# Gather indices copied eight groups ahead, used rows awaited by GpSimd, addresses taken ahead of waits in the last stage

**Trace summary.** One profiled execution on the slowest core, in us unless ns is written; L12 is line 12 of the kernel. 1 busy time (PEld: TensorE's weight loads), 2 busy tenths in 40 slices (PEclk: granted clock), 3 DMA queues, 4 the chain that ended last, 5 costly groups with the idle time before them and its releaser, 6 DMA issues.

```text
span 10336.8 us, 139844 instructions
## 1 busy us (share of the span) xinstructions
PE 6776.3 (66%) x29613; PEld 5097.9 (49%) x29614; DVE 5057.0 (49%) x16299; ACT 1338.3 (13%) x4061; POOL 7179.4 (69%) x7578
## 2 busy tenths in 40 slices
PE   4666666666666666666666666777777777667665
PEld 3444444444444444434444444666666666666665
DVE  3333333343333333433333333766777676777777
ACT  0000000010000000000000000222222222344445
POOL 6777777757777777577777777577777777444443
PEclk5555555565555555555555555888888888777777
DMA  3222222222222222222222222566666666333333
GB/s 86 53 53 53 53 53 53 53 65 53 53 53 53 53 53 53 70 53 53 53 53 53 53 53 51 162 172 172 174 173 174 172 174 171 111 111 112 113 111 111
DMA packets 935452, 929.28 MB, mean 90 GB/s; under 512 B 254994, under 2 KB 745243, under 8 KB 935382
## 3 DMA queue, kind: packets, MB, share of 16 engines
q0 software_dynamic: 240448, 548.24, 20.2%
q1 hardware_dynamic: 629540, 264.34, 9.2%
q10 hardware_dynamic: 65426, 116.27, 4.2%
HBM read 782.72 MB, written 143.75 MB: 90 GB/s over the span
## 4 chain that ended last, share of the span: by engine, by line
POOL 53%; issue 29%; DVE 7%; DMA 5%; DVEq 2%; PE 2%; ACT 1%; POOLq 0%; SPq 0%; ACTq 0%
POOL rows L612 52%; DVE agg L1210 3%; DVE big L1428 2%; DMA rows<-table_p,idx_now 2%; DMA idx_now<-src_t 2%; PE psum L1047 1%; DVEq L383 1%; DMA big<-lo_rows 1%; DVEq L1210 1%; PE psum L929 1%; POOLq L617 0%; DVEq L1428 0%; ACT hot L817 0%; DMA table_g<-work 0%; ACT work L846 0%
## 5 line engine op out<-in xcount | busy, mean ns | idle before, releaser
L916 PE MATMUL psum<-rows,hot 128*128 128x128 f32 x9984 | 3905.7, 495 | 2350.1 <-DMA rows<-table_g,idx_now 1573.8
L916 PEld LDWEIGHTS psum<-rows,hot 128*128 128x128 f32 x9984 | 2501.0, 311 | 3754.7 <-issue 1720.2
L612 POOL DMA_INDIRECT rows<-table_g,idx_now x3328 | 3143.5, 945 | 1136.5 <-issue 1013.5
L1221 DVE TENSOR_TENSOR agg<-agg,psum 128x128 f32 x4992 | 1433.7, 287 | 4057.9 <-PE psum L916 3523.3
L612 POOL DMA_INDIRECT rows<-table_p,idx_now x1664 | 1713.5, 1030 | 518.7 <-issue 479.5
L612 POOL DMA_INDIRECT rows<-in_x,idx_now x1664 | 1572.2, 945 | 507.1 <-issue 507.1
L654 POOL TENSOR_SCALAR hot<-iota_f,big 128x128 f32<-128x128 f32 x832 | 677.5, 824 | 805.6 <-DVE big L1437 805.6
L1017 PE MATMUL psum<-rows,ident 128*128 128x129 f32 x3328 | 840.2, 341 | 553.2 <-DMA rows<-table_p,idx_now 544.6
L1047 PE MATMUL psum<-rows,hot 128*128 128x128 f32 x3328 | 722.5, 380 | 450.5 <-DVE agg L1210 399.2
L1017 PEld LDWEIGHTS psum<-rows,ident 128*128 128x128 f32 x3328 | 622.6, 233 | 682.5 <-issue 405.4
L1047 PEld LDWEIGHTS psum<-rows,hot 128*128 128x128 f32 x3328 | 614.4, 270 | 537.6 <-ACT hot L817 286.1
(11 more groups left out here) (149 smaller groups left out, 4019.5 us busy)
## 6 DMA issues: line engine op xcount, KB each, us to landing
x_of<-rows SPq DMA_DIRECT2D x416, 256.0 KB
rows<-x_of SPq DMA_DIRECT2D x416, 256.0 KB, 3.1
rows<-table_g,idx_now POOLq DMA_INDIRECT x3328, 2.5
work<-rel_rows ACTq DMA_DIRECT2D x208, 256.0 KB, 3.8
big<-lo_rows ACTq DMA_DIRECT2D x208, 256.0 KB, 3.5
rows<-in_x,idx_now POOLq DMA_INDIRECT x1664, 2.5
rows<-table_p,idx_now POOLq DMA_INDIRECT x1664, 3.0
idx_now<-src_t SPq DMA_DIRECT2D x832, 4.0 KB
```

The costliest lines, as they stand in the source:

```text
L612: pool.indirect_dma_start(out=slots[:, j, 0:wide], out_offset=None, in_=table, in_offset=bass.IndirectOffsetOnAxis(ap=idx_now[:, j:j + 1], ...
L916: ins = pe.matmul(ps[t % HALF][:, 0:D], hot[:, t % HALF, :], row_of(t, D), start=True, stop=True)
L1221: dve.tensor_tensor(to, to, ps[j][:, 0:D], ALU.add).then_inc(added[j], 1)
```

**Old kernel.**

- median of three runs: 10350.73 us
- the profiled execution, its own time / span of the trace: 10338.56 us / 10336.8 us
- busy TensorE / VectorE / ScalarE / GpSimd: 6776.3 / 5057.0 / 1338.3 / 7179.4 us
- granted TensorE clock, mean share of full speed: 0.624
- the chain that ended last: GpSimd / issue / VectorE / DMA: 53% / 29% / 7% / 5%

**Reference program.**

```python
def _L0_gnn_ref(h, src, dst, W1, b1, W2, b2, eps):
    for l in range(W1.shape[0]):                      # 3 layers
        agg = segment_sum(h[src], dst, num_segments=n)
        z = (1.0 + eps[l]) * h + agg
        h = maximum(z @ W1[l] + b1[l], 0.0) @ W2[l] + b2[l]
    return h

def _L1_gnn_ref(h, w, a, src, dst):
    hij = concatenate([h[src], h[dst]], axis=-1)
    exp_e = exp(leaky_relu(hij @ w, 0.2) @ a)
    att = exp_e / segment_sum(exp_e, src, num_segments=N)[src]
    return segment_sum(h[src] * att, dst, num_segments=N)

x = layernorm(x + _L0_gnn_ref(x, ...))
x = layernorm(x + _L1_gnn_ref(x, ...))
```

**Modification.**

`idx_now` grows from 16 to 64 columns, and eight semaphores instead of two tell that a group's copy has landed. SyncE copies a group's indices as soon as the group eight before has been used. In the layer sums GpSimd waits itself, before every four gathers, for `rows_used`; in the attention pass it still waits for `free`. In VectorE's additions, and for one operand of the weights, the address is worked out (`lower_ap`) before the waits; in the last pass the copy of `rel_both` goes ahead of the lookup's wait, window numbers are loaded 16 at a time instead of 8, and the additions wait for four products at a time instead of two.

```diff
+AHEAD = 8
+LAP = AHEAD * HALF
+LAPS = T // LAP
...
-        idx_now = sb("idx_now", [P, TPI], i32)
+        idx_now = sb("idx_now", [P, LAP], i32)
...
-        staged = sems("staged", 2)
+        staged = sems("staged", AHEAD)
...
-        USED = HALF
+        USED = TPI
...
+        def laps(no, lap):
+
+            return 16 * (no * LAPS + lap + 1)
...
+            def stage(lane, group):
+
+                sp.dma_start(idx_now[:, lane * HALF:(lane + 1) * HALF], src_t[:, ds(group * HALF, HALF)]).then_inc(staged[lane], 16)
...
+            def stage_ahead(no):
+
+                with sp.Fori(0, LAPS - 1) as i:
+                    for lane in range(AHEAD):
+                        sp.wait_ge(rows_used, USED + no * T + i * LAP + (lane + 1) * HALF)
+                        stage(lane, (i + 1) * AHEAD + lane)
+                for lane in range(AHEAD):
+                    sp.wait_ge(rows_used, USED + no * T + (LAPS - 1) * LAP + (lane + 1) * HALF)
+                    stage(lane, lane)
...
-                pool.wait_ge(staged[h], gathers(no, turn))
-                if no == LAYER_A:
-                    pool.wait_ge(free, 2 * turn + h + 1)
-                stand_alone(pool)
-                for j in range(h * HALF, (h + 1) * HALF):
-                    pool.indirect_dma_start(out=slots[:, j, 0:wide], out_offset=None, in_=table,
-                                            in_offset=bass.IndirectOffsetOnAxis(ap=idx_now[:, j:j + 1], axis=0)) \
-                        .then_inc(row_in[j], 16)
+            def gather(lane, j, table, wide):
+
+                slot = (lane * HALF + j) % TPI
+                at = lane * HALF + j
+                pool.indirect_dma_start(out=slots[:, slot, 0:wide], out_offset=None, in_=table,
+                                        in_offset=bass.IndirectOffsetOnAxis(ap=idx_now[:, at:at + 1], axis=0)) \
+                    .then_inc(row_in[slot], 16)
 
             def gather_rows(no, table, wide):
-                with pool.Fori(0, TURNS) as i:
-                    for h in range(2):
-                        gather_half(no, i, h, table, wide)
+                with pool.Fori(0, LAPS) as i:
+                    for lane in range(AHEAD):
+                        pool.wait_ge(staged[lane], laps(no, i))
+                        if no == LAYER_A:
+                            pool.wait_ge(free, i * AHEAD + lane + 1)
+                            stand_alone(pool)
+                        for j in range(HALF):
+                            if no != LAYER_A and j % QUAD == 0:
+                                pool.wait_ge(rows_used, USED - TPI + no * T + i * LAP + lane * HALF + j + QUAD)
+                                stand_alone(pool)
+                            gather(lane, j, table, wide)
...
+            def sums_of(window):
+
+                to = agg[:, ds(window * D, D)]
+                dve.lower_ap(to)
+                return to
+
             def add_tile(t, window, sums, summed):
 
+                to = sums_of(window)
                 if summed:
                     dve.wait_ge(rows_used, USED + LAYER_B * T + t + summed)
                 dve.wait_ge(bank_free, HALF + t)
-                to = agg[:, ds(window * D, D)]
                 dve.tensor_tensor(to, to, sums, ALU.add).then_inc(bank_free, 1)
...
             def weights_of(s, group, lap, more):
 
+                here = slice(s * HALF, (s + 1) * HALF)
+                dve.wait_ge(hot_act, len(HOT_ACT) * (group + 1))
+                dve.wait_ge(hot_pool, len(HOT_POOL) * (group + 1))
+                dve.tensor_copy(rel_2[:, :, here], rel_both[:, :, ds(group * HALF, HALF)])
                 dve.wait_ge(looked_up, group + 1)
...
                 own.add(ins)
+                given = exp_both[:, :, ds(TPI + group * HALF, HALF)]
+                dve.lower_ap(given)
                 own.wait()
-
-                dve.wait_ge(hot_act, len(HOT_ACT) * (group + 1))
-                dve.wait_ge(hot_pool, len(HOT_POOL) * (group + 1))
-                here = slice(s * HALF, (s + 1) * HALF)
-                dve.tensor_copy(rel_2[:, :, here], rel_both[:, :, ds(group * HALF, HALF)])
                 dve.tensor_tensor(weight_2[:, :, here], rden_e[:, here].rearrange("p (o t) -> p o t", o=1).to_broadcast([P, 2, HALF]),
-                                  exp_both[:, :, ds(TPI + group * HALF, HALF)], ALU.mult).then_inc(weight_ready, 1)
+                                  given, ALU.mult).then_inc(weight_ready, 1)
 
-            def add_half(turn, h):
+            def add_half(turn, h, windows):
                 group = 2 * turn + h
-                windows = load_windows(group * HALF, DVE_E)
                 for j in range(HALF):
-                    add_tile(group * HALF + j, windows[j], ps[j // 2][:, (j % 2) * D:(j % 2 + 1) * D], 2 - 2 * (j % 2))
+                    add_tile(group * HALF + j, windows[h * HALF + j], ps[j // 2][:, (j % 2) * D:(j % 2 + 1) * D],
+                             0 if j % QUAD else QUAD)
+
+            def turn_windows(turn):
+                return load_windows(turn * TPI, DVE_E, TPI)
...
                 for h in range(2):
                     weights_of(1 - h, 2 * i + h + 1, i + h, True)
                     hot_lo(1 - h, 2 * i + h + 3, i + 1 + h)
-                    add_half(i, h)
+                    if h == 0:
+                        windows = turn_windows(i)
+                    add_half(i, h, windows)
```

More of the change, by code:

```diff
@@ L58 @@
 LO_HOTS = 2
+AHEAD = 8
+LAP = AHEAD * HALF
+LAPS = T // LAP
 assert EP * EC == E and QROWS >= T and PP * PC == QPAD - E
-assert QROWS == T
+assert QROWS == T and LAPS * LAP == T
 class Count:
@@ L459, in _, with stage_first @@
             sp.dma_start(tile_win[:, :], tile_info.rearrange("r p -> (r p)").rearrange("(o t) -> o t", o=1)).then_inc(info_in, 16)
[L461 to L467, removed]
-                for h in range(2):
-                    stage_half(h, h)
-                    if no == LAYER_A:
[L471 to L478, removed]
+            def stage(lane, group):
+                sp.dma_start(idx_now[:, lane * HALF:(lane + 1) * HALF], src_t[:, ds(group * HALF, HALF)]).then_inc(staged[lane], 16)
+            def stage_first():
+                for lane in range(AHEAD):
[7 more added lines that the diff above has]
+                    sp.wait_ge(rows_used, USED + no * T + (LAPS - 1) * LAP + (lane + 1) * HALF)
+                    stage(lane, lane)
             def keep_half(turn, h):
@@ L486, in keep_half, with release @@
                                  slots[:, q * QUAD:(q + 1) * QUAD, PW:ROW]).then_inc(kept[h], 16)
-            def stage_and_keep():
[L490 to L499, removed]
+            def release(group_turn, h):
+                sp.wait_ge(kept[h], 32 * (group_turn + 1))
+                stand_alone(sp)
+                sp.wait_ge(rows_used, USED + LAYER_A * T + group_turn * TPI + (h + 1) * HALF)
+                sp.sem_inc(free, 1)
+            def stage_and_keep():
+                sp.sem_inc(free, 2)
+                with sp.Fori(0, LAPS - 1) as i:
+                    for lane in range(AHEAD):
+                        turn, h = i * (AHEAD // 2) + lane // 2, lane % 2
+                        keep_half(turn, h)
+                        stage(lane, (i + 1) * AHEAD + lane)
+                        release(turn, h)
+                for lane in range(AHEAD):
+                    turn, h = (LAPS - 1) * (AHEAD // 2) + lane // 2, lane % 2
+                    keep_half(turn, h)
+                    if lane < AHEAD - 2:
+                        release(turn, h)
             def store_g(stage_no, b):
@@ L510, in _ @@
             sp.wait_ge(g_taken, QUADS)
-            begin(0)
+            stage_first()
             sp.wait_ge(g_ready, 2)
@@ L515, in _ @@
             sp.dma_start(lo_rows.rearrange("(r p) e -> p r e", p=P), g_lo16).then_inc(lo_out, 16)
-            stage_rest(0)
+            stage_ahead(0)
             for b in range(BLOCKS):
                 store_g(0, b)
-            begin(1)
-            stage_rest(1)
+            stage_ahead(1)
             for b in range(BLOCKS):
@@ L524, in _ @@
                 load_x(b)
-            begin(2)
-            stage_rest(2)
+            stage_ahead(2)
             for k in range(BLOCKS + 2):
@@ L534, in _ @@
                     sp.dma_start(table_block(table_p, b), p_rows[:, b % 3, 0:n_chunks(b), :]).then_inc(p_stored[b % 3], 16)
-            begin(LAYER_A)
             stage_and_keep()
@@ L603, in _ @@
             gather_edges(edge_dst, g_dst, dst_in)
-            def gather_half(no, turn, h, table, wide):
-                pool.wait_ge(staged[h], gathers(no, turn))
-                if no == LAYER_A:
-                    pool.wait_ge(free, 2 * turn + h + 1)
-                stand_alone(pool)
-                for j in range(h * HALF, (h + 1) * HALF):
-                    pool.indirect_dma_start(out=slots[:, j, 0:wide], out_offset=None, in_=table,
```

(33 more changed lines are left out.)

**Estimate beforehand.** GpSimd's gathers were to bound the layer sums and attention (no gain), VectorE and then the low-index load loop the last stage: 7.02 to 6.55 us a group, 0.47 x 208 = 98 us, so 10350 becomes 10252 us, range 10175 to 10325.

**Effect.** Change in run time: +1.1%.

The changed kernel takes 10457.22 us (median of six runs, 10451.68 to 10464.22), the kernel before 10346.9 us beside it: a ratio of 1.0107, 95% interval 1.0094 to 1.012. It is 110 us slower where about 98 us less was forecast. The profiled execution's span is 10457.7 us against 10336.8 us.

The account below looks back on a forecast made before the run.

Parts of the forecast that it names:

- GpSimd's stream of gathers: Layer sums and attention stage: GpSimd issuing gathers one after another sets the end, 945 ns of work and 0.34 us gap each.
- copying indices further ahead: Index copies eight groups ahead: remove nothing that is waited for, since that wait did not lengthen GpSimd's gap where looked at.
- GpSimd's new waits: Waits for used rows between gathers: counted as zero, hidden behind the fixed gap, at most a few us where layers begin.
- the sum's silent term: Layer sums: no term was given for VectorE's changed additions, so they counted as zero; gathers were taken at 945 ns.
- The way in which it was to end slower: Layer sums: 1248 new waits each lengthen GpSimd's gap by 0.1 us, 125 us, giving about 10375; slower by over 0.2% 0.06.
- the addresses: Last pass: addresses worked out behind waits cost roughly 0.1 us an addition; with the earlier copy up to 1.1 us a group.
- The second loop: Last pass: weights' end to ScalarE's next low-index load and its landing, 6.3 us, stops a group's gain sooner than 5.9 us.
- an allowance for jitter: Last pass: the second loop's 6.3 us was raised to 6.55 us a group for jitter in both loops.

**Why the prediction was wrong.**

The main cause of the measured outcome: in the three layer sums VectorE's additions became faster, and the operation that makes the next four one-hot matrices, which follows them, came to begin about 0.4 us ahead of a gather's start instead of just behind one. The operation lasts 0.68 us and reads both inputs from SBUF, and GpSimd's gather that begins inside it is held, mostly by 0.12 to 0.30 us. One gather in four is hit, GpSimd issues gathers without a break and sets the end there, and so 257 us were added to its gathers. With the old place of the address calculation put back in the layer sums alone, the kernel took 10204.84 us instead of 10457.22; with that part alone put into the kernel before, it rose from 10351.39 to 10603.57 us. With one input of the operation moved to PSUM, and the same overlap, the gathers took 944 ns again and the kernel 10197.44 us.

Point by point:

- That GpSimd's stream of gathers sets the end of the layer sums was right, and it is what made the hold cost its full length. That copying indices further ahead gains nothing, and that GpSimd's new waits cost nothing, was right as well: with the last pass changed in both kernels, these two together moved the time by 4 us (10208.45 us without, 10204.84 us with them), between ranges that meet. In the attention pass 25.9 us of GpSimd's idle time had ended with such a copy, which the prediction did not see; after the change 25.9 us ended with the release of slots instead, and the pass took 2224.7 us for 2219.4.
- The step that failed is the sum's silent term, zero for VectorE's part of the change in the layer sums. The prediction took a gather's 945 ns as given, asked only what the new waits do to GpSimd's gap, and said nothing of the faster additions in the layer sums. But they move the operation behind them, 1.58 - 1.25 = 0.33 us by the additions and some 0.1 us by their earlier start, so that a gather begins inside it, and the mean gather went from 945 to 995 ns. The trace of before had the warning: the operation began mostly 0 to 0.2 us after a gather's start, and eight gathers of 4992 that began 0.04 to 0.06 us after the operation took 1.44 to 1.46 us. That the kernel before escaped the hold was a matter of less than a tenth of a microsecond.
- The way in which it was to end slower, 0.1 us more in each gap of GpSimd at the new waits, had half the size (125 us for 257) and the wrong place: the gaps stayed as they were (0.30 us between neighbours), and the gathers grew.
- In the last pass the forecast was right about the addresses and too small in size. Idle time between the additions of a group went from 0.143 to 0.035 us, near the 0.1 us counted for the address and as much as in the layer sums, where the address alone was moved and four additions went from 1.58 to 1.25 us. A group went from 7.02 to 6.35 us, where 6.55 was forecast. The second loop, the load of the low indices, was to hold every group to 6.3 us and an allowance for jitter. It does stop VectorE (its waits for it went from 1.5 to 69.2 us in 1200 us), but in every second group only. From the end of the weights it takes 6.4 us until the load is there and VectorE goes on, and from there 6.3 us of VectorE's own work until the weights' end two groups on: 12.7 us for two groups. So 6.35 us is half of that sum and not the loop, and that it lies so near to the loop's 6.3 us is partly luck. With the new last pass alone the kernel before fell to 10208.45 us, by 143 us, for the 98 us forecast.

The Trainium skill bears on the cause. SBUF — State Buffer, section "Who interferes with whom", says that a VectorE instruction with two SBUF inputs contends with a GpSimd instruction that reads SBUF, and that the one to issue second is blocked. The traces agree where the gather is second: gathers that start 0.25 us inside the operation take 0.304 us longer, and with one input from PSUM the hold is gone. They show no block the other way round: an operation that began 0.05 to 0.35 us after a gather did took 0.68 to 0.70 us, as long as elsewhere. The same section adds, as inferred, that `tensor_tensor` did not stall the DMA of an earlier probe because it takes only the read interface and making descriptors needs the write interface. Here a `tensor_tensor` does hold an indirect gather, by up to 0.52 us. Which of the gather's accesses is held, that of the indices or another, no run here shows.

**What to carry to other kernels.**

An engine off the critical path can still slow the one on it, as VectorE's operation with two SBUF inputs slowed GpSimd's gathers here: before making it faster, look where its operations fall against the other's starts, since a few tenths of a microsecond decide. When one engine issues gathers without a break, count VectorE's operations that read two inputs from SBUF, and take one input from elsewhere (here PSUM, 260 us in 10457) rather than trust to timing. When a group's mean grows and its median does not, look for the few that grew and for what they have in common in the timeline.

**What the runs showed of the hardware.**

A GpSimd gather that begins d us after VectorE's 0.68 us operation with two SBUF inputs takes about 0.55 - d us longer (d from 0.04 to 0.45 us, extra 0.52 to 0.115 us); one that begins up to 0.1 us before it takes 944 ns. An operation of the same shape and length with one input in PSUM holds none. Working out an address with a register behind a wait cost about 0.1 us an addition: four additions took 1.58 us with it and 1.25 us with the address ahead of the waits. An increment of a semaphore and a wait that is already met, which GpSimd now runs before every fourth gather of the layer sums, cost nothing that shows: the gap is 0.30 us with and without.
